# Eleven embedding tables by one-hot products in pairs, and gathers in units of three

## The diff under test

Eleven tables are looked up for the whole batch (two of 1,250 rows in ten chunks and nine of 1,000 rows in eight); 15 remain to be gathered. One instruction on VectorE makes the one-hot matrices of two tables; ScalarE makes none. Chunks have 128 rows, and the last one the rest. The ids are loaded once as 11 rows, and a product with a selecting matrix spreads a row over all partitions, from where ScalarE copies it. Table parts live in a ring of 36 chunks. A unit of gathers is three transfers (one or two at the end), in eight row buffers for wide and blocked rows alike. The warm-up products stay. The dense features get a second, contiguous copy for the first layer. The order of TensorE's program is written anew.

```diff
-ONEHOT = [2, 3, 4, 9, 10, 17, 18]
+ONEHOT = [2, 0, 5, 3, 4, 9, 10, 17, 18, 20, 22]
+ROWS = [1000] + [1250] * 2 + [1000] * 8
+GROUPS = [(0,), (1, 2), (3, 4), (5, 6), (7, 8), (9, 10)]
+CHUNKS = [8] + [10] * 2 + [8] * 8
+OH_BUFS, ID_BUFS = 8, 2
+RING = 36
-PARTS = [(0, DMAS - 1), (DMAS - 1, DMAS)]
-ROW_BUFS, WIDE_BUFS = R, 2
+UNIT_DMAS = 3
+ROW_BUFS = 8
...
# GpSimd
+            for u, (t, r, first, count) in enumerate(UNITS):
+                if u >= ROW_BUFS:
+                    pool.wait_ge(unit_done, u - ROW_BUFS + 1)
+                for m in range(count):
+                    n = t * TILE_DMAS + first + m
+                    pool.indirect_dma_start(
+                        out=rows[:, u % ROW_BUFS, m, :], out_offset=None, in_=gather_tables,
+                        in_offset=bass.IndirectOffsetOnAxis(ap=index[:, n:n + 1], axis=0)
+                    ).then_inc(rows_landed[u % ROW_BUFS], 16)
...
# ScalarE
+            def copy_ids(g):
+                n = len(GROUPS[g])
+                act.wait_ge(ids_spread, g + 1)
+                if g >= ID_BUFS:
+                    act.wait_ge(onehot_ready, GROUP_START[g - ID_BUFS + 1])
+                nc.scalar.activation(ids_rep[:, g % ID_BUFS, 0:n, :], ps_ids[:, 0:n], ACT.Copy).then_inc(ids_rep_ready, 1)
...
# VectorE
+            def one_hots(g, c0, c1):
+                if c0 == 0:
+                    dve.wait_ge(ids_rep_ready, g + 1)
+                n = len(GROUPS[g])
+                kind = 0 if CHUNKS[GROUPS[g][0]] == CHUNKS[0] else 1
+                for c in range(c0, c1):
+                    j = GROUP_START[g] + c
+                    if j >= OH_BUFS:
+                        dve.wait_ge(onehot_used, j - OH_BUFS + 1)
+                    nc.vector.tensor_scalar(onehot[:, j % OH_BUFS, 0:n, :], ids_rep[:, g % ID_BUFS, 0:n, :],
+                                            row_no[:, kind, c:c + 1], None, ALU.is_equal).then_inc(onehot_ready, 1)
...
+            for g in range(2, len(GROUPS)):
+                one_hots(g, 0, 1)
+                low_part(GROUPS[g][0], 0)
+                one_hots(g, 1, 2)
+                low_part(GROUPS[g][1], 0)
+                one_hots(g, 2, GROUP_CHUNKS[g])
+            nc.vector.memset(pads(1, TILES), 0.0).then_inc(pad_ready, 1)
...
+            last_lookup_evacuate()
...
# TensorE
+            def spread_ids(g):
+                if g:
+                    pe.wait_ge(ids_rep_ready, g)
+                pe.wait_ge(select_ready, 1 if GROUPS[g][-1] < 3 else 2)
+                for j, i in enumerate(GROUPS[g]):
+                    last = nc.tensor.matmul(ps_ids[:, j], select[:, i, :], ids_real[:, :], start=True, stop=True)
+                last.then_inc(ids_spread, 1)
...
+            def unit_transpose(u):
+                count = UNITS[u][3]
+                if u >= 2:
+                    pe.wait_ge(unit_out, u - 1)
+                pe.wait_ge(rows_landed[u % ROW_BUFS], landed(u))
+                for m in range(count):
+                    last = nc.tensor.transpose(ps_unit[u % 2][:, m * P:(m + 1) * P], rows[:, u % ROW_BUFS, m, :], ident[:, :])
+                last.then_inc(unit_done, 1)
...
+            lookup(5, 0, 4)
+            unit_transpose(7)
+            lookup(5, 4, 8)
+            unit_transpose(8)
             pe.wait_ge(pad_ready, 2)
+            pe.wait_ge(lookup_out, NOH - 1)
+            pe.wait_ge(last_lookup_out, 1)
+            gram_products(0, 0)
+            gram_products(0, 1)
+            gram_products(0, 2)
+            gram_products(0, 3)
+            unit_transpose(9)
             pe.wait_ge(lookup_out, NOH)
+            pe.wait_ge(last_lookup_out, 2)
             gram_products(1, 0)
             gram_products(1, 1)
+            unit_transpose(10)
+            gram_products(1, 2)
+            gram_products(1, 3)
+            unit_transpose(11)
             zt_transpose(0)
```

More of the change, by code:

```diff
@@ L42 @@
 E = Q // R
-ONEHOT = [2, 3, 4, 9, 10, 17, 18]
+ONEHOT = [2, 0, 5, 3, 4, 9, 10, 17, 18, 20, 22]
 NOH = len(ONEHOT)
-MIXED = 20
-OH_ROWS, OH_CHUNKS = 1000, 8
-OH_K = OH_ROWS // OH_CHUNKS
+ROWS = [1000] + [1250] * 2 + [1000] * 8
+GROUPS = [(0,), (1, 2), (3, 4), (5, 6), (7, 8), (9, 10)]
+CHUNKS = [8] + [10] * 2 + [8] * 8
+LAST_K = [rows - P * (chunks - 1) for rows, chunks in zip(ROWS, CHUNKS)]
+MAX_CHUNKS = max(CHUNKS)
+EDGE = 96
+GROUP_CHUNKS = [CHUNKS[g[0]] for g in GROUPS]
+GROUP_OF = [g for g, members in enumerate(GROUPS) for _ in members]
+GROUP_START = [sum(GROUP_CHUNKS[:g]) for g in range(len(GROUPS) + 1)]
+PIECES = [[(0, 2), (2, 4), (4, 8)]] + [[(0, 5), (5, 10)]] * 2 + [[(0, 8)]] * 8
+PIECE_ORDER = [(i, k) for g in GROUPS for k in range(len(PIECES[g[0]])) for i in g]
+OH_BUFS, ID_BUFS = 8, 2
+RING = 36
+RING_AT = []
+for chunks in CHUNKS:
+    at = RING_AT[-1] + CHUNKS[len(RING_AT) - 1] if RING_AT else 0
+    RING_AT.append(at if at + chunks <= RING else 0)
+BEFORE = [max((j for j in range(i) if RING_AT[j] < RING_AT[i] + CHUNKS[i] and RING_AT[i] < RING_AT[j] + CHUNKS[j]),
+              default=None) for i in range(NOH)]
+EDGE_CHUNKS = [RING_AT[i] + CHUNKS[i] - 1 for i in range(NOH)
+               if not any(RING_AT[j] <= RING_AT[i] + CHUNKS[i] - 1 < RING_AT[j] + CHUNKS[j] for j in range(i))]
 GATHERED = [t for t in range(TABLES) if t not in ONEHOT]
@@ L104, with units_for, landed @@
 LATE = 14
[L105 to L115, removed]
+UNITS = []
+for tile in range(TILES):
+    UNITS.append((tile, None, 0, NWIDE))
+    for r in range(R):
+        UNITS.append((tile, r, NWIDE + r * DMAS, DMAS))
+tile, r, first, count = UNITS.pop()
+UNITS += [(tile, r, first, count - 1), (tile, r, first + count - 1, 1)]
+NU = len(UNITS)
+def units_for(t, r):
+    return NU if (t, r) == (TILES - 1, R - 1) else t * (R + 1) + r + 2
+def landed(u):
+    return 16 * sum(UNITS[v][3] for v in range(u % ROW_BUFS, u + 1, ROW_BUFS))
 def tower(nc, ids_gather, ids_oh, dense, tables, gather_tables, w1_dense, w1_pairs, b1, w2, b2, w3, y):
@@ L130, in tower @@
         index = sb("index", [P, TILES * TILE_DMAS], i32)
-        ids_rep = sb("ids_rep", [P, NOH + 1, B], i32)
+        ids_rows = sb("ids_rows", [NOH, B], i32)
+        ids_real = sb("ids_real", [NOH, B], f32r)
+        select = sb("select", [NOH, NOH, P], f32r)
+        ids_rep = sb("ids_rep", [P, ID_BUFS, 2, B])
         dense_sb = sb("dense_sb", [P, TILES, D])
-        wide = sb("wide", [P, WIDE_BUFS, NWIDE, D])
-        rows = sb("rows", [P, ROW_BUFS, DMAS, D])
+        dense_t = dense_sb.rearrange("d t (s q) -> d t s q", s=S)
+        rows = sb("rows", [P, ROW_BUFS, UNIT_DMAS, D])
         feat = sb("feat", [P, TILES, Q, S, FP])
         ident = sb("ident", [P, P])
[L137 to L145, removed]
+        row_no_i = sb("row_no_i", [P, 2, MAX_CHUNKS], i32)
+        row_no = sb("row_no", [P, 2, MAX_CHUNKS])
+        raw = sb("raw", [P, RING, D])
+        hi = sb("hi", [P, RING, D], f32r)
+        lo = sb("lo", [P, RING, D], f32r)
+        onehot = sb("onehot", [P, OH_BUFS, 2, B], f32r)
         turned = sb("turned", [P, G1, Q])
@@ L175, in tower @@
[L175 to L182, removed]
@@ new lines, in tower @@
+        w1_landed, w23_landed = sem("w1_landed"), sem("w23_landed")
+        raw_landed = [[sem(f"raw_landed{i}_{k}") for k in range(len(PIECES[i]))] for i in range(NOH)]
+        rows_landed = [sem(f"rows_landed{i}") for i in range(ROW_BUFS)]
+        ident_ready, pad_ready, edge_ready = sem("ident_ready"), sem("pad_ready"), sem("edge_ready")
+        row_no_i_ready, row_no_ready = sem("row_no_i_ready"), sem("row_no_ready")
+        index_ready, dense_weights_ready = sem("index_ready"), sem("dense_weights_ready")
@@ L221, in _ @@
                                pattern=[[-1, P]], channel_multiplier=1).then_inc(ident_ready, 1)
-            pool.memset(pads(0, TILES // 2), 0.0).then_inc(pad_ready, 1)
+            pool.iota(row_no_i[:, 1, 0:9], pattern=[[1, 9]], base=0, channel_multiplier=9).then_inc(row_no_i_ready, 1)
+            pool.iota(row_no_i[:, 1, 9:10], pattern=[[1, 1]], base=9 * P, channel_multiplier=1).then_inc(row_no_i_ready, 1)
             pool.wait_ge(index_ready, 1)
[L225 to L244, removed]
+            for u, (t, r, first, count) in enumerate(UNITS):
[7 more added lines that the diff above has]
+                    ).then_inc(rows_landed[u % ROW_BUFS], 16)
         @block.sync
@@ L262, in _ @@
[L262 to L266, removed]
-            sp.dma_start(dense_sb[:, :, :], dense.rearrange("(t p) d -> p t d", p=P)).then_inc(dense_landed, 16)
[L268 to L272, removed]
+            sp.dma_start(ids_rows[:, :], ids_oh).then_inc(ids_rows_landed, 16)
@@ new lines, in load_table @@
+            def load_table(i, k):
+                a, b = PIECES[i][k]
+                n = CHUNKS[i] - 1
+                if k == 0 and BEFORE[i] is not None:
+                    sp.wait_ge(lo_ready, hi_order(BEFORE[i], len(PIECES[BEFORE[i]]) - 1))
+                at = RING_AT[i]
+                main = min(b, n)
```

(262 more changed lines are left out.)

265 lines of the change are left out of this document (106 added, 159 removed).

## The computation

```python
e = jnp.stack([tbl_0[ids[:, 0]], ..., tbl_25[ids[:, 25]]], axis=1)
combined = jnp.concatenate([dense_features[:, None, :], e], axis=1)   # 512 x 27 x 128
interactions = jnp.einsum('bfd,bgd->bfg', combined, combined)
z = jnp.concatenate([dense_features, interactions[:, iu, ju]], axis=1)  # 351 pairs, f < g
h = jnp.concatenate([z, dense_features], axis=1)
h = jnp.maximum(h @ W_top1 + b_top1, 0.0)     # 512 wide
h = jnp.maximum(h @ W_top2 + b_top2, 0.0)     # 256 wide
y = h @ W_top3
```

## The kernel as it stood

| what | value |
|---|---|
| median of 3 runs | 121.76 us (121.49 to 122.44) |
| the profiled execution's own time, its span | 122.54 us, 120.5 us |
| busy: TensorE / weight load / VectorE / ScalarE / GpSimd | 94.5 / 80.3 / 47.4 / 54.5 / 81.9 us |
| chain that ended last, by engine | GpSimd 61%, issue 17%, TensorE 14%, DMA 5% |
| gathers | 64 of 1,070 ns and 10 of 1,134 ns mean |
| 12 to 24 us, 24 to 36 us: VectorE busy | 10.09 of 12 us, 12.00 of 12 us |
| 42 to 105 us: TensorE busy, granted clock | 47.0 of 63 us, 0.74 to 0.82 |

### Profiler output for the unedited kernel

The page is one execution under the profiler, slowest core; times in us unless marked ns, Lnnn a source line. Parts: engine busy times, 40 slices in busy tenths (PEclk is TensorE's granted clock), DMA queues, the critical chain, the costliest instruction groups (busy, mean ns, idle before and its releaser), DMA issues.

```text
span 120.5 us, 3452 instructions
## 1 busy us (share of the span) xinstructions
PE 94.5 (78%) x1468; PEld 80.3 (67%) x1468; DVE 47.4 (39%) x125; ACT 54.5 (45%) x121; POOL 81.9 (68%) x82
## 2 busy tenths in 40 slices
PE   4967398989999754996897274949976559979993
PEld 4845376858888443985896153849965449959890
DVE  5287967999999320015021024010210520026222
ACT  4073559989999805335135031423243330544030
POOL 7777788778877776777767677776777767700000
PEclk9999999999999998559999755595897685999999
DMA  2899999999998821212212122121221213100000
GB/s 60 235 256 265 244 244 243 254 239 251 243 268 208 217 79 49 65 49 57 61 45 63 46 61 53 48 67 44 60 54 44 71 44 69 45 22 5 0 0 1
DMA packets 8268, 13.34 MB, mean 111 GB/s; under 512 B 2414, under 2 KB 3438, under 8 KB 8254
## 3 DMA queue, kind: packets, MB, share of 16 engines
q1 hardware_dynamic: 5886, 8.28, 28.2%
q0 software_dynamic: 2368, 4.85, 16.4%
HBM read 13.13 MB, written 0.00 MB: 109 GB/s over the span
## 4 chain that ended last, share of the span: by engine, by line
POOL 61%; issue 17%; PE 14%; DMA 5%; POOLq 1%; DVE 1%
POOL rows L226 51%; POOL wide L226 8%; DMA rows<-in_gather_tables,index 5%; PE ps L637 4%; PE ps L687 3%; PE ps L631 3%; POOL feat L222 1%; PE ps L613 1%; POOLq L121 1%; PE ps L603 1%; PE ps L694 1%; DVE h L489 0%; PE ps L625 0%; POOL ident L220 0%; DVE y_sb L495 0%
## 5 line engine op out<-in xcount | busy, mean ns | idle before, releaser
L226 POOL DMA_INDIRECT rows<-in_gather_tables,index x64 | 68.5, 1070 | 19.5 <-issue 19.2
L340 ACT ACTIVATE feat<-ps 128x384 f32<-128x384 f32 (+1 forms) x32 | 17.9, 631 | 27.7 <-PE ps L603 27.6
L603 PE MATMUL ps<-ident,rows 128*128 128x128 f32 x64 | 12.8, 313 | 15.9 <-DMA rows<-in_gather_tables,index 15.4
L446 DVE TENSOR_SCALAR onehot<-ids_rep,row_no 125x512 fp32r<-125x512 int32 (+1 forms) x56 | 22.9, 467 | 2.4 <-DMA ids_rep<-in_ids_oh 2.4
L568 PE MATMUL ps<-onehot,hi 125*128 125x512 f32 (+1 forms) x56 | 22.3, 401 | 1.5 <-ACT hi L292 1.2
L572 PE MATMUL ps<-onehot,lo 125*128 125x512 f32 (+1 forms) x56 | 21.5, 387 | 0.2 <-DVE lo L431 0.2
L603 PEld LDWEIGHTS ps<-ident,rows 128*128 128x128 f32 x64 | 8.1, 155 | 19.5 <-issue 14.4
L613 PE MATMUL ps<-feat 128*32 128x26 f32 x1024 | 16.3, 216 | 0.8 <-ACT feat L340 0.7
L613 PEld LDWEIGHTS ps<-feat 128*32 128x32 f32 x1024 | 14.5, 132 | 3.3 <-issue 1.7
L637 PEld LDWEIGHTS ps<-pairsT,w_pairs_sb 117*128 117x128 f32 x96 | 14.8, 221 | 0.2
L637 PE MATMUL ps<-pairsT,w_pairs_sb 117*128 117x128 f32 x96 | 14.9, 303 | 0.0
(11 more groups left out here) (40 smaller groups left out, 76.5 us busy)
## 6 DMA issues: line engine op xcount, KB each, us to landing
raw<-in_tbl SPq DMA_DIRECT2D x16, 224.0 KB
ids_rep<-in_ids_oh SPq DMA_DIRECT2D x8, 256.0 KB, 8.4
rows<-in_gather_tables,index POOLq DMA_INDIRECT x64, 2.7
w_pairs_sb<-in_w_pairs SPq DMA_DIRECT2D x1, 702.0 KB
w_dense_sb<-in_w_dense SPq DMA_DIRECT2D x1, 512.0 KB
w_sb<-in_w SPq DMA_DIRECT2D x1, 512.0 KB
raw<-in_tbl SPq DMA_DIRECT2D x16, 26.0 KB
dense_sb<-in_dense SPq DMA_DIRECT2D x1, 256.0 KB, 8.0
```

Of the source, the lines that this page charges most:

```text
L226: return pool.indirect_dma_start(out=out, out_offset=None, in_=gather_tables, in_offset=bass.IndirectOffsetOnAxis(ap=index[:, t * TILE_DMA ...
L340: nc.scalar.activation(feat[:, t, r * E:(r + 1) * E, :, first:first + (b - a) * PER_DMA].rearrange("d e s f -> d f s e"), ps_feat[j][:, 0: ...
L446: nc.vector.tensor_scalar(onehot[0:OH_K, n % OH_BUFS, batch], ids_rep[0:OH_K, i, batch], row_no[0:OH_K, c:c + 1], None, ALU.is_equal).then ...
L603: last = nc.tensor.transpose(ps_feat[j][:, (m - a) * P:(m - a + 1) * P], rows[:, slot, m, :], ident[:, :])
```

## Expected

The new limit was taken to be VectorE, then TensorE: lookups end at about 59 us, then about 42 us of work and some 8 us of gaps give a 109 us span, 1 us more timed: 110 us, range 104 to 117.

## Measured

New time over old: 1.031, so slower.

The changed kernel takes 125.86 us (median of 10 runs, 124.85 to 127.61) where the kernel before takes 121.68 us. The ratio is 1.031, with a 95% interval of 1.026 to 1.037: it is slower by 3.1%. The profiled execution took 124.57 us, its span is 122.8 us.

What follows compares the result with a forecast made beforehand.

Steps and rivals of the forecast that it cites:

- the sum: Whole kernel: lookups to about 59 us, then about 42 us of work and some 8 us of gaps; span 109 us.
- The gathers: GpSimd: 60 gathers left of 74, at 1.25 to 1.38 us each, ending near 80 to 86 us.
- The prediction's end at 59 us: Lookup stage: from a start near 7 us, with two late fills, lookups end at about 59 us instead of 42.
- 51 us of work: VectorE in the lookup stage: one-hots, low parts and the rest sum to 48 us, with port disturbance 51 us.
- a disturbance at a port: VectorE in the lookup stage: port disturbance raises its work from 48 to 51 us.
- Its 49 us in the sum: TensorE in the lookup stage: 184 products at 0.23 us take 42 us, with spread ids, dense and nine units about 49.
- The rival that would have made it slower: VectorE lookups: 1024-wide one-hot takes 1.2 us, lookups end near 78 us, kernel 128 us; slower overall given 0.06.
- the 50 us behind the lookups: Behind the lookups: pair products and three layers, about 42 us at full clock, plus some 8 us of dependency gaps.
- 42 us of work: Behind the lookups: pair products and three layers at full clock, from 12.64 us and clock-scaled 47.0 us, less work moved forward.
- some 8 us of dependency gaps: Behind the lookups: waits between dependent steps, some 8 us added to the work of pair products and layers.
- The forecast of the direction: Whole kernel against the one before: faster 0.90, within 1% 0.04, slower 0.06.

Runs made afterwards that it cites:

- the mixed order: Changed kernel with tile 1's products mixed with tile 0's transposes and first layer, tile 0 packed before unit 11's copy: 119.60 us (0.989 of before), again 120.26 us (0.990).

## Looking back

### Why the prediction was wrong

The prediction said 110 us: GpSimd's gathers no longer bind, the lookups end at 59 us, and 50 us of pair products and layers follow. Measured were 125.86 us, and 122.8 us for the profiled span where the sum gave 109.

**The main cause of the slowdown** is that the change moved the limit from the gathers to a path on which TensorE does everything in series. Eleven tables looked up for the whole batch hold TensorE until 62.2 us, so that the first pair product starts at 63.7 us instead of 41.3 us (+22.4 us). The 59.1 us behind its start are 20.1 us fewer than before, and so do not pay for it. Two runs show both halves of it. With two of the eleven tables given back to the gathers, eight gathers more, the pair products started 7.3 us earlier and the kernel took 119.9 us (4 runs, without an interval). With the lookups kept and only the order behind them mixed, so that pauses and a wait were hidden, it took 120.3 us where the unedited change took 125.3 us on the same chip. Either was enough to bring the kernel from 3% slower to about 1% under the kernel before.

**The gathers were nearly right, and worth nothing at the end.** The prediction had them end at 80 to 86 us; they ended at 87.6 us, and GpSimd's share of the chain fell from 61% to 1%. What the 14 gathers saved, 16 us, is there and lies beside the path.

**The lookups were sized nearly right, with the wrong engine as the limit.** The prediction's end at 59 us became 62.2 us, and the copies of the last unit and the last table into the feature buffer put the pair products at 63.7 us. VectorE was named as the limit, with 51 us of work and 0.70 us for the one-hot of two tables, 1,024 columns wide. These one-hots followed each other every 0.66 to 0.68 us; the 3 us that the sum added for a disturbance at a port are not seen in them, and VectorE was busy for 46.1 us. TensorE was busy in 51.9 of the 53.7 us, so TensorE was the limit. Its 49 us in the sum became 53.7: about 2.5 us by first products at the lower clock, 0.43 us apart instead of 0.23, and 1.8 us by two waits for low parts. Of the 13.8 us by which the span missed its 109, the lookups and the copies behind them are 4.7, and the part behind is 9.1.

**The rival that would have made it slower did not happen.** It had the one-hot of 1,024 columns run at the pace of the low part (a subtraction of two arrays), 1.2 us, with an end at 128 us. The time came near that for another reason. The low part of the same width did take 1.22 us, but the one-hot 0.68 us. The Trainium skill, in VectorE: DVE Perf Modes, section Mode 2×_2P, says that an operation with one tensor source can give two results per cycle from SBUF to SBUF and that one with two tensor sources cannot; the traces agree, with 0.68 and 1.22 us for 1,024 columns.

**The step that failed is the 50 us behind the lookups**, 42 us of work and "some 8 us of dependency gaps". It took 59.1 us: 46.0 us busy, 13.1 us idle. The work was 4 us short, worked out from busy times at two levels of the clock; about 1.6 us of that is an estimate for 78.6 to 82.1 us, where TensorE was busy for 3.17 us at a granted clock of 0.51, and where the rest was lost is open. The gaps were 5 us short, and that is a term that the sum did not have: TensorE stopped three times for 4.84 us in the pair products of the first two tiles, waiting for its own instructions: the stops came 256 of them apart, and each ended 2.3 us after a transfer of instructions had begun. Without these stops 8.3 us of idle time are left, close to the 8 us of the sum. In the kernel before, these products came in pieces between waits for gathers, and TensorE's idle time in front of them was 0.8 us in all, most of it for copies; the forecast had nothing for the same products in one row. Of the 8.3 us, 1.7 went to the order on ScalarE, which packed the first tile only behind a copy that had to wait for all products of the second. When half of the products of two tiles were left out, two of the three pauses went, and the one that stayed came after 960 of TensorE's instructions, in the second tile, where the first had come after 961, in the first tile; the kernel took 115.9 us.

The forecast of the direction took both misses to fail. With the late start alone the span would have been 63.7 + 50 = 113.7 us, with the long part behind alone 59 + 59.1 = 118.1 us, both under the 120.5 us of before; together they are 122.8 us.

### What to carry to other kernels

Work that is moved from an engine that binds to another has to be laid end to end on that other engine, to the end of the kernel: here the gathers ended 16 us earlier, and TensorE's lookups pushed all that followed by 22 us. Where the waits of one engine go, look at what they hid: very short instructions in a long row can outrun the loading of the instructions themselves. Mix them with longer ones, as the mixed order did (5 us, with the packing moved as well), and look whether an engine that works in program order has a late copy ahead of something that the path needs.

### What the hardware showed that was not expected

- TensorE stops at fixed counts of its instructions when they are short. The pair products with their weight loads run at 13 to 15 ns a pair (40 in 0.61 us, 48 in 0.65 us), so 128 pairs last about 2 us. The stops came 256 instructions apart (weight loads, matmuls and waits), that is, about every 127 matmuls, at the same counts in four programs. They lasted 0.5 to 2.0 us and ended 2.3 to 2.8 us after a transfer on the instruction queue had begun. The transfers are 0.20 MB in 12, about 16 KB each. With 31 matmuls fewer in front, the stops moved from 223 products to 127 and 255.
- The Trainium skill, in Runtime: NRT & Kernel Launch, section Instruction fetch mechanics, says that instructions come in blocks of 16 KiB, 256 of them, and that crossing such a boundary is mostly hidden. The block size agrees with the stops, 256 of TensorE's instructions apart; that the crossing is hidden does not hold for this row of short products, where three crossings cost 4.84 us.
- The length of the same stop differs between executions: 1.72 and 2.02 us in two profiles of the changed kernel, 1.07 and 1.33 us in two of the mixed order, at the same instruction of the same program up to there. What sets when the transfer begins was not tried.
